# Mixing of expert results a tile later and nearer its use, gathers ahead of quantisation, Gelu table in the last expert tile

## The chip, the cores and the metric

The kernel runs on one core of one Trainium2 chip. The time is that of the whole program on the device in microseconds, from one launch; the median of three runs before the change is 385.16 us.

## The reference, cut to what matters

2048 tokens (32 sequences of 64 steps, 256 numbers each) go through two layers, each a recurrence over the 64 steps and a feed-forward part:

```python
# layer 0
h = tanh(h * (1 - alpha) + sigmoid(h @ Wh.T + z_t @ Wz.T + b) * z_t)   # 64 steps
g = einsum(x, W_A); scores = sqrt(sum(g * g)); top 2 of 8 experts, softmax of the two scores
y = silu(g @ W_B) * (x @ W_up) @ W_down, per chosen expert
x = x + sum(w_e * y_e)
# layer 1
h = tanh(x_t @ Wx + b + h @ Wh)                                        # 64 steps
q(h) = round(h * 127 / max|h|) * max|h| / 127                          # per token
hid = gelu(q(h) @ ternary(w1)); out = x + q(hid) @ ternary(w2)
```

## The kernel before, in words

Tokens lie in order of time: 16 tiles of 128 tokens, each tile being four steps (s = 0 to 3) of all 32 sequences. The program is written by hand, engine by engine; every engine works off its own list in order, and semaphores are the only ties between the lists. A wait at the head of an engine's list holds up all that stands behind it.

After the first recurrence and the choice of experts come 39 expert tiles (`expert_tile`), which store their results to `y_rows` in memory. Then the second recurrence runs: `tanh_tile(k)` on each engine, for k = 0 to 15 and a few more to drain. In step s of tile k

- TensorE does `recur` (L793: 8 matmuls with the high half of the last state; L800: 4 with the low half, which wait for `lo2`) and then other work of neighbouring tiles;
- ScalarE takes the tanh twice, once as fp16 into `h_hi` (L736), once into a bank (L737), then copies, quantises (L723) or takes the Gelu (L711) for other tiles;
- VectorE subtracts (L1673, `h_lo`), then does its share for other tiles.

The other work is a pipeline over tiles. For tile t: POOL gathers the two expert results of each token (`gather_y`, L524) into `ya` and `yb`; VectorE mixes them into the token rows (`combine_first` L1591, `combine_second` L1596) and splits the sum in a high and a low half (`x1_high` L1603, `x1_low` L1607); TensorE transposes these (`x1_transposed` L1063, waits for `x1_split`), ScalarE copies them (`copy_x1t`, L697), TensorE projects them (`x1_project`), and only then can tile t enter the recurrence. Behind the recurrence, tile by tile: `token_major` (L1083), `peak_input`, `scale_input`, `quantise_input`, `hidden` (L1099), `gelu`, `peak_hidden` (L1642), `scale_hidden` (L1651), `quantise_hidden` on POOL (L540), `hq_transposed` (L1108), `down_quantised` (L1116) and `write_out` (L1663).

Where this work stands in the steps is written out. Before the change VectorE mixes tile k+3 in (k,1) and (k,2), takes its high half in (k,3) and its low half in (k+1,1). TensorE transposes tile k+1 in (k,0), first thing behind `recur`. The first tiles are written apart. There are two buffers for `ya` and `yb` each (by parity), so the gather of tile t waits until tile t-2 is mixed (`x1_ready`). In the trace, tiles 6 to 13 of TensorE and ScalarE and 8 to 11 of VectorE are a hardware loop over two tiles.

ScalarE's Gelu needs another table than its Silu; a Gelu of one number per partition, result unused, loads it in step (1,3) (L741).

## Time and profile before

| | |
|---|---|
| median of 3 runs | 385.16 us (385.1 to 385.43) |
| the profiled execution | 385.06 us, its span 383.0 us |
| TensorE matmul busy | 321.4 us, 84% |
| VectorE busy | 265.5 us, 69% |
| ScalarE busy | 233.7 us, 61% |
| POOL busy | 215.8 us, 56% |
| chain that ended last | TensorE 49%, VectorE 9%, ScalarE 4%, DMA 4% |
| second recurrence and what drains behind it | from 283 us to the end |

The page follows one profiled execution. The shares of busy time are means over stages: experts run from about 125 to 283 us, the second recurrence behind them, and the last 18 us drain the pipeline. Ends of matmuls are modelled, so a matmul's cost is read from one start to the next.

### The profile page before, as it was taken

Reading aid. Unit: us, or ns where it says so; the run is one execution under the profiler, and the core shown is the slowest. Engines: PE = TensorE matmul, PEld = TensorE weight load, DVE = VectorE, ACT = ScalarE, POOL = GpSimd, SP = SyncE. Lnnn points to the kernel's source line nnn. Section 1 sums busy time; section 2 is a strip of 40 time slices with the busy share of each in tenths; the row PEclk is TensorE's granted clock in tenths of the full one; section 3 lists DMA queues with packets and bytes.
Section 4 is the critical chain, followed back from the end, with each engine's and each line's share of the span. In section 5 each row is a group of like instructions: output and inputs, shape, how many; then the busy total and the mean of one; then the engine's idle time right before and its main releaser. Section 6 shows DMA issues by size and latency. Waiting matters only on the chain.

```text
span 383.0 us, 11985 instructions
## 1 busy us (share of the span) xinstructions
PE 321.4 (84%) x3816; PEld 228.1 (60%) x3817; DVE 265.5 (69%) x922; ACT 233.7 (61%) x733; POOL 215.8 (56%) x203
## 2 busy tenths in 40 slices
PE   2687777776755789999999999999986989999962
PEld 1444444444433367777777777777775778888831
DVE  5545556568996379587587788663545889999771
ACT  2355666665545646555565655556445889889971
POOL 5639999999923454454545654655106456663230
PEclk9999999999896899999999999999997899999998
DMA  7993174571394132222222332343312122221001
GB/s 211 201 388 126 43 268 163 205 270 44 117 358 146 49 123 90 67 76 82 76 81 75 94 88 80 87 95 70 78 43 75 53 61 87 77 82 56 31 28 41
DMA packets 22536, 42.95 MB, mean 112 GB/s; under 512 B 3986, under 2 KB 14610, under 8 KB 21604
## 3 DMA queue, kind: packets, MB, share of 16 engines
q0 software_dynamic: 6560, 23.17, 20.1%
q1 hardware_dynamic: 15664, 19.31, 15.9%
q8 instruction: 21, 0.34, 0.4%
q14 instruction: 15, 0.12, 0.1%
q10 hardware_dynamic: 276, 0.01, 0.0%
HBM read 28.97 MB, written 13.50 MB: 111 GB/s over the span
## 4 chain that ended last, share of the span: by engine, by line
PE 49%; DVE 9%; ACT 4%; DMA 4%; issue 3%; POOL 1%; POOLq 0%; DVEq 0%; ACTq 0%
PE bank L1001 13%; PE bank L977 13%; PE bank L964 4%; PE bank L989 4%; DMA z_lo<-y_rows,slot_i 3%; PE bank L955 2%; PE bank L1116 2%; DVE peak L1642 2%; PE bank L1099 2%; PE bank L793 2%; PE bank L957 1%; PE bank L800 1%; DMA gs<-gate_rows,row_of_slot 1%; DVE z L1381 1%; ACT z_hi L711 1%
## 5 line engine op out<-in xcount | busy, mean ns | idle before, releaser
L502 POOL DMA_INDIRECT xs<-hs_rows,row_of_slot x39 | 37.0, 948 | 68.7 <-PE bank L957 53.7
L793 PE MATMUL bank<-h_hi,wrec_hi 128*128 128x32 f16 x512 | 43.6, 180 | 29.4 <-ACT h_hi L600 28.1
L793 PEld LDWEIGHTS bank<-h_hi,wrec_hi 128*128 128x128 f16 x512 | 34.2, 97 | 56.0 <-ACT h_hi L600 49.7
L977 PE MATMUL bank<-wup_s,xt 128*128 x234 | 63.1, 379 | 0.0
L1001 PE MATMUL bank<-wdn_s,wrec 128*128 x468 | 57.7, 273 | 0.3 <-ACT wrec L646 0.3
L1001 PEld LDWEIGHTS bank<-wdn_s,wrec 128*128 128x128 f16 x468 | 45.2, 98 | 14.5 <-issue 1.1
L1497 DVE TENSOR_TENSOR wrec<-bank,wrec 128x512 f16<-128x512 f32 x39 | 27.0, 692 | 35.2 <-ACT wrec L646 34.8
L524 POOL DMA_INDIRECT z_lo<-y_rows,slot_i x32 | 32.3, 1008 | 27.5 <-issue 26.4
L505 POOL DMA_INDIRECT gs<-gate_rows,row_of_slot x39 | 37.4, 958 | 11.9 <-issue 11.6
L1236 DVE TENSOR_TENSOR_SCAN bank<-bank,terms 128x128 f32<-128x128 f32 x64 | 27.6, 431 | 22.0 <-ACT bank L596 19.8
L793 PE MATMUL bank<-h_hi,wrec_lo 128*128 128x32 f16 x512 | 42.1, 178 | 0.0
L640 ACT ACTIVATE z_lo<-bank 128x256 f32<-128x256 f32 x39 | 15.0, 384 | 41.1 <-PE bank L1001 41.1
L800 PE MATMUL bank<-h_lo,wrec_hi 128*128 128x32 f16 x512 | 33.6, 180 | 4.5 <-DVE h_lo L1673 3.5
L540 POOL TENSOR_SCALAR z<-z_hi,quant 128x1024 f16<-128x1024 f32 x16 | 17.9, 1119 | 33.1 <-DVE quant L1656 33.1
L654 ACT ACTIVATE xt<-bank 128x512 f16<-128x512 f16 x39 | 23.3, 597 | 17.6 <-PE bank L957 17.6
L793 PEld LDWEIGHTS bank<-h_hi,wrec_lo 128*128 128x128 f16 x512 | 32.6, 98 | 2.2 <-issue 0.3
L600 ACT ACTIVATE h_hi<-bank 128x64 f16<-128x64 f32 x64 | 14.3, 224 | 28.6 <-DVE bank L1236 28.6
L977 PEld LDWEIGHTS bank<-wup_s,xt 128*128 128x128 f16 x234 | 22.9, 98 | 11.0
L646 ACT ACTIVATE wrec<-bank 128x512 f16<-128x512 f32 x39 | 23.3, 598 | 8.2 <-PE bank L989 6.7
L596 ACT ACTIVATE bank<-bank 128x64 f32<-128x64 f32 x64 | 13.3, 208 | 24.4 <-PE bank L800 19.9
L800 PEld LDWEIGHTS bank<-h_lo,wrec_hi 128*128 128x128 f16 x512 | 21.7, 97 | 10.5 <-DVE h_lo L1673 3.8
L1508 DVE TENSOR_TENSOR terms<-terms,bank 128x512 f32<-128x512 f32 x39 | 26.4, 678 | 0.0
(249 smaller groups left out, 937.3 us busy)
## 6 DMA issues: line engine op xcount, KB each, us to landing
y_rows<-z_lo SPq DMA_DIRECT2D x39, 128.0 KB, 1.8
stage<-wup POOLq DMA_DIRECT2D x2, 2048.0 KB, 11.0
gate_rows<-ga_s SPq DMA_DIRECT2D x16, 256.0 KB, 3.0
stage<-wdn POOLq DMA_DIRECT2D x2, 2048.0 KB, 8.8
stage<-wb SPq DMA_DIRECT2D x2, 1024.0 KB, 13.7
hs_rows<-hs_out SPq DMA_DIRECT2D x16, 128.0 KB, 2.4
stage<-w POOLq DMA_DIRECT2D x2, 1024.0 KB, 7.5
stage<-x_tm POOLq DMA_DIRECT2D x1, 2048.0 KB, 14.9
```

The costliest lines, as they stand in the source:

```text
L502: pool.indirect_dma_start(out=xs[par][:, :], out_offset=None, in_=hs_dram[0:tokens, :], in_offset=bass.IndirectOffsetOnAxis(ap=row_of_slot ...
L505: pool.indirect_dma_start(out=gs[par][:, 0:R], out_offset=None, in_=ga_dram[0:tokens * E, :], in_offset=bass.IndirectOffsetOnAxis(ap=row_o ...
L524: pool.indirect_dma_start(out=(ya, yb)[c][par][:, :], out_offset=None, in_=y_dram[0:tiles * P, :], in_offset=bass.IndirectOffsetOnAxis(ap= ...
L646: sc.activation(act_t[:, 0, :, :].rearrange("p k t -> p (k t)"), bank[(7, 3)[par]][:, :], ACT.Copy).then_inc(at_hi_r, 1)
L654: sc.activation(xt[par][:, :, :, :].rearrange("p a k t -> p (a k t)"), bank[0][:, 0:D].bitcast(F16), ACT.Copy).then_inc(xt_ready, 1)
L793: mm(fm(par)[:, ft, cols], w[:, m, kt, fcols], h_hi[pp][:, kt, pcols], start=False, stop=True, skip_group_check=True)
L800: ins = mm(fm(par)[:, ft, cols], wrec_hi[:, m, kt, fcols], h_lo[pp][:, kt, pcols], start=False, stop=True, skip_group_check=True)
L977: ins = mm(bank[4 + par][:, :], xt[par][:, b, kt, :], w_slice(wup_s, a, kt, e), start=kt == 0 and n == 0, stop=kt == KT - 1 and n == 2)
L1001: ins = mm(bank[6][:, 0:D], act_t[:, a, ft, :], w_slice(wdn_s, b, ft, e), start=n == 0, stop=n == len(todo) - 1)
L1236: ve.tensor_tensor_scan(flat(v[:, :, :, :]), flat(gate[:, :, :, :]), flat(terms[:, par, s]), 0.0, ALU.mult, ALU.add).then_inc(v_ready, 1)
L1497: ve.tensor_tensor(act_t[:, 1, :, :].rearrange("p k t -> p (k t)"), bank[(7, 3)[par]][:, :], act_t[:, 0, :, :].rearrange("p k t -> p (k t) ...
L1508: ve.tensor_tensor(act[:, :], silu[:, :], bank[4 + par][:, :], ALU.mult).then_inc(act_r, 1)
```

## The change

It moves work between steps; the operations and their shapes stay the same.

- Mixing: from k = 3, VectorE mixes tile k+2 (both halves) in (k,1), takes its high half in (k,2) and its low half in (k,3). In the first tiles: tile 2 as before, tile 3 in (1,3) and (2,0), tile 4 in (2,2).
- Transposes and projection: tile 3's transposes move from (2,0) to (2,2), tile 4's from (3,0) to (3,1), with their copies on ScalarE; tile 3's projection is all in (2,3). From k = 4, `x1_transposed(k+1)` stays in (k,0).
- Gathers: from k = 2, POOL gathers tile k+3 (before: from k = 1, tile k+4), ahead of `quantise_hidden(k-3)` and not behind it, but for k = 3.
- The unused Gelu that loads the table moves from (1,3) to the last expert tile.
- In tiles 2 and 3, the first step's state goes to bank 6, not 3.

```diff
--- before.py
+++ after.py
@@ -221,7 +221,10 @@
             return bank[b][:, 0:n * P].rearrange("p (k t) -> p k t", k=n)
 
         def state(k, s):
-            b = 3 if s else 2 if isinstance(k, int) and k == 0 else 6
+            if isinstance(k, int) and k in (2, 3):
+                b = 6
+            else:
+                b = 3 if s else 2 if isinstance(k, int) and k == 0 else 6
             return bank[b][:, D:D + KT * BATCH].rearrange("p (k b) -> p k b", k=KT)
 
         def fm16(b, n):
@@ -541,11 +544,13 @@
                                    ).then_inc(hq_ready, 1)
 
             def tanh_tile(k, par):
-                if live(k - 3):
+                if k == 3:
+                    quantise_hidden(0, 0)
+                if k >= 2 and live(k + 3):
+                    gather_y(k + 3, 1 - par, 0)
+                    gather_y(k + 3, 1 - par, 1)
+                if live(k - 3) and k != 3:
                     quantise_hidden(k - 3, 1 - par)
-                if k >= 1 and live(k + 4):
-                    gather_y(k + 4, par, 0)
-                    gather_y(k + 4, par, 1)
 
             gather_y(2, 0, 0, FIRST + 3 * E)
             gather_y(2, 0, 1, FIRST + 3 * E)
@@ -671,6 +676,8 @@
                     act_high(j - 1, 1 - par)
                 if live(j + 2, STILES):
                     copy_in(j + 2, par)
+                if isinstance(j, int) and j == STILES - 1:
+                    sc.activation(warm[:, 2:3], c_round[:, :], ACT.Gelu)
                 if live(j - 1, STILES):
                     store_tile(j - 1, (q - 1) % 4)
 
@@ -737,13 +744,13 @@
                         sc.activation(state(k, s), fm(par)[:, :, cols], ACT.Tanh).then_inc(h2_ready, 1)
                     if isinstance(k, int) and (k, s) == (0, 0):
                         store_tile(STILES - 1, (STILES - 1) % 4)
-                    if isinstance(k, int) and (k, s) == (1, 3):
-                        sc.activation(warm[:, 2:3], c_round[:, :], ACT.Gelu)
                     if s == 0:
                         if live(k - 4):
                             copy_hqt(k - 4, 1)
-                        if live(k + 1):
+                        if live(k + 1) and not (isinstance(k, int) and k in (2, 3)):
                             copy_x1t(k + 1)
+                    if isinstance(k, int) and (k, s) in ((2, 2), (3, 1)):
+                        copy_x1t(k + 1)
                     if s == 1:
                         if live(k - 2):
                             gelu(k - 2, par, 0)
@@ -1128,7 +1135,7 @@
                     if isinstance(k, int) and (k, s) == (0, 0):
                         down(STILES - 1, expert(1))
                     if s == 0:
-                        if live(k + 1):
+                        if live(k + 1) and not (isinstance(k, int) and k in (2, 3)):
                             x1_transposed(k + 1, 1 - par)
                         if live(k - 1):
                             if isinstance(k, int) and k == TILES:
@@ -1136,19 +1143,23 @@
                             token_major(k - 1, 1 - par)
                         if live(k - 2):
                             hidden(k - 2, 0)
+                    if isinstance(k, int) and (k, s) in ((2, 2), (3, 1)):
+                        x1_transposed(k + 1, 1 - par)
                     if s == 1:
                         if live(k - 2):
                             hidden(k - 2, 1)
                         if live(k - 4):
                             down_quantised(k - 4, 0)
                     if s == 2:
-                        if live(k + 1):
+                        if live(k + 1) and not (isinstance(k, int) and k == 2):
                             x1_project(k + 1, 1 - par, 0)
                         if live(k - 3):
                             hq_transposed(k - 3)
                     if s == 3:
                         if live(k - 1):
                             xq_transposed(k - 1)
+                        if isinstance(k, int) and k == 2:
+                            x1_project(k + 1, 1 - par, 0)
                         if live(k + 1):
                             x1_project(k + 1, 1 - par, 1)
                         if live(k - 4):
@@ -1664,7 +1675,7 @@
                                         ALU.mult, ALU.add).then_inc(out_ready, 1)
 
             def tanh_tile(k, par):
-                early = isinstance(k, int) and k < 2
+                at = k if isinstance(k, int) else TILES // 2
                 for s in range(SPT):
                     if live(k):
                         n = SPT * k + s
@@ -1673,6 +1684,11 @@
                         ve.tensor_tensor(h_lo[par][:, :, cols], state(k, s), h_hi[par][:, :, cols],
                                          ALU.subtract).then_inc(lo2, 1)
                     if s == 0:
+                        if at == 2:
+                            combine_second(3, 1)
+                            x1_high(3, 1)
+                        if at == 3:
+                            x1_low(4, 0)
                         if live(k - 3):
                             quantiser_hidden(k - 3, 1 - par)
                         if live(k - 5):
@@ -1680,33 +1696,35 @@
                         if live(k - 1):
                             peak_input(k - 1)
                     if s == 1:
+                        if at == 2:
+                            x1_low(3, 1)
                         if live(k - 1):
                             scale_input(k - 1, 1 - par)
-                        if early:
+                        if live(k + 2) and at not in (1, 2):
                             combine_first(k + 2, par)
                             combine_second(k + 2, par)
-                        if live(k + 2) and not early:
-                            x1_low(k + 2, par)
-                        if live(k + 3) and not early:
-                            combine_first(k + 3, 1 - par)
                     if s == 2:
-                        if early:
-                            x1_high(k + 2, par)
-                            x1_low(k + 2, par)
+                        if at == 0:
+                            x1_high(2, 0)
+                            x1_low(2, 0)
+                        if at == 2:
+                            combine_first(4, 0)
+                            combine_second(4, 0)
                         if live(k - 2):
                             peak_hidden(k - 2, par, 0)
-                        if live(k + 3) and not early:
-                            combine_second(k + 3, 1 - par)
+                        if live(k + 2) and at >= 3:
+                            x1_high(k + 2, par)
                     if s == 3:
+                        if at == 1:
+                            combine_first(3, 1)
                         if live(k - 2):
                             floor_hidden(k - 2)
                             peak_hidden(k - 2, par, 1)
                             scale_hidden(k - 2)
-                        if early and k == 1:
-                            combine_first(4, 0)
-                            combine_second(4, 0)
-                        if live(k + 3) and not (early and k == 0):
-                            x1_high(k + 3, 1 - par)
+                        if at == 2:
+                            x1_high(4, 0)
+                        if live(k + 2) and at >= 3:
+                            x1_low(k + 2, par)
 
             for k in range(8):
                 tanh_tile(k, k % 2)
```

VectorE's list, inside the second recurrence at a tile where nothing is special. First before, from the first half of the mix in step 1 to the next tile's `h_lo`:

```order
L1591 SCALAR_TENSOR_TENSOR wrec<-z_lo,mixw,stage 128x256
L1673 TENSOR_TENSOR h_lo<-bank,h_hi 128x2x32
L1642 TENSOR_REDUCE peak<-z_hi 128x1
L1596 SCALAR_TENSOR_TENSOR stage<-z_lo,mixw,wrec 128x256
L1673 TENSOR_TENSOR h_lo<-bank,h_hi 128x2x32
L1647 TENSOR_SCALAR peak<-peak 128x1
L1642 TENSOR_REDUCE peak<-z_hi 128x1
L1651 SCALAR_TENSOR_TENSOR peak<-peak,c_inv 128x1
L1603 TENSOR_SCALAR x_second<-stage 128x256
L1673 TENSOR_TENSOR h_lo<-bank,h_hi 128x2x32
```

and now, the same steps:

```order
L1602 SCALAR_TENSOR_TENSOR wrec<-z_lo,mixw,stage 128x256
L1607 SCALAR_TENSOR_TENSOR stage<-z_lo,mixw,wrec 128x256
L1684 TENSOR_TENSOR h_lo<-bank,h_hi 128x2x32
L1653 TENSOR_REDUCE peak<-z_hi 128x1
L1614 TENSOR_SCALAR x_second<-stage 128x256
L1684 TENSOR_TENSOR h_lo<-bank,h_hi 128x2x32
L1658 TENSOR_SCALAR peak<-peak 128x1
L1653 TENSOR_REDUCE peak<-z_hi 128x1
L1662 SCALAR_TENSOR_TENSOR peak<-peak,c_inv 128x1
L1618 TENSOR_TENSOR x_second<-stage,x_second 128x256
L1684 TENSOR_TENSOR h_lo<-bank,h_hi 128x2x32
```

L1591 is `combine_first` (now L1602), L1596 `combine_second` (L1607), L1603 `x1_high` (L1614), L1607 `x1_low` (L1618), L1642 the maximum of the hidden values (L1653). `combine_second` has moved one step forward, `x1_high` one forward, and `x1_low`, which stood in step 1 of the next tile, now stands in step 3, the last row before the next tile's `h_lo`. A row of TensorE in the next tile's step 0 waits for it.

POOL's list at the start of the second recurrence, before:

```order
L524 DMA z_lo<-y_rows,slot_i 128x256 x10
L540 TENSOR_SCALAR z<-z_hi,quant 128x1024
L524 DMA z_lo<-y_rows,slot_i 128x256 x2
L540 TENSOR_SCALAR z<-z_hi,quant 128x1024
L524 DMA z_lo<-y_rows,slot_i 128x256 x2
L540 TENSOR_SCALAR z<-z_hi,quant 128x1024
```

and now:

```order
L527 DMA z_lo<-y_rows,slot_i 128x256 x8
L543 TENSOR_SCALAR z<-z_hi,quant 128x1024
L527 DMA z_lo<-y_rows,slot_i 128x256 x4
L543 TENSOR_SCALAR z<-z_hi,quant 128x1024
L527 DMA z_lo<-y_rows,slot_i 128x256 x2
L543 TENSOR_SCALAR z<-z_hi,quant 128x1024
```

L524 (now L527) is `gather_y`, two to a tile; L540 (L543) is `quantise_hidden`. The list before gathers tiles 2 to 6 ahead of the first quantisation, the new one 2 to 5, then 6 and 7, and from there each pair stands ahead of its quantisation.

ScalarE's list at the end of the expert tiles, before:

```order
L664 ACTIVATE terms<-bank 128x512
L646 ACTIVATE wrec<-bank 128x512
L640 ACTIVATE z_lo<-bank 128x256
L646 ACTIVATE wrec<-bank 128x512
L736 ACTIVATE h_hi<-bank 128x2x32
```

and now:

```order
L669 ACTIVATE terms<-bank 128x512
L651 ACTIVATE wrec<-bank 128x512
L680 ACT_TABLE_LOAD
L680 ACTIVATE warm<-c_round 128x1
L645 ACTIVATE z_lo<-bank 128x256
L651 ACTIVATE wrec<-bank 128x512
L743 ACTIVATE h_hi<-bank 128x2x32
```

The table load and the unused Gelu (`warm`) now stand behind `act_high` of expert tile 37 (L646, now L651) and ahead of that tile's result copy (L640, now L645).

## Rows read from the trace of the kernel before

**Rows 1.** Chain of waits, 278 to 345 us: start, length, what.
```profile
289.14 2.75 DMA z_lo<-y_rows,slot_i
...
293.80 1.28 ACT L741
...
304.67 4.80 DMA z_lo<-y_rows,slot_i
```

**Rows 2.** Timeline of VectorE, early tiles: start, length, engine, line, operation [idle before].
```profile
288.63 0.22 DVE L1673 TENSOR_TENSOR h_lo<-bank,h_hi 128x64 f16<-128x64 f32 x1 [0.73 <-ACT bank L737]
...
289.58 0.23 DVE L1673 TENSOR_TENSOR h_lo<-bank,h_hi 128x64 f16<-128x64 f32 x1 [0.40 <-ACT bank L737]
...
291.92 0.48 DVE L1591 SCALAR_TENSOR_TENSOR wrec<-z_lo,mixw,stage 128x256 f32<-128x256 f32 x1 [1.74 <-DMA z_lo<-y_rows,slot_i]
...
294.48 0.48 DVE L1591 SCALAR_TENSOR_TENSOR wrec<-z_lo,mixw,stage 128x256 f32<-128x256 f32 x1 [0.44 <-DMA z_lo<-y_rows,slot_i]
...
295.00 0.48 DVE L1596 SCALAR_TENSOR_TENSOR stage<-z_lo,mixw,wrec 128x256 f32<-128x256 f32 x1
...
304.89 0.21 DVE L1673 TENSOR_TENSOR h_lo<-bank,h_hi 128x64 f16<-128x64 f32 x1
...
307.08 0.23 DVE L1673 TENSOR_TENSOR h_lo<-bank,h_hi 128x64 f16<-128x64 f32 x1 [0.22 <-ACT bank L737]
```

**Rows 3.** Timeline of TensorE, tiles 1, 5 and 6.
```profile
288.91 0.27 PE L800 MATMUL bank<-h_lo,wrec_hi 128*128 128x32 f16 x4
...
316.31 0.38 PE L1063 MATMUL bank<-ident,x_second 128*128 128x128 f16 x4
...
316.80 0.59 PE L1099 MATMUL bank<-w_q,wrec 128*128 128x512 f16 x2
...
317.43 0.25 PE L800 MATMUL bank<-h_lo,wrec_hi 128*128 128x32 f16 x4
...
321.08 0.38 PE L1063 MATMUL bank<-ident,wrec 128*128 128x128 f16 x4
```

**Rows 4.** Timeline of VectorE, steps (5,3) to (6,1).
```profile
315.75 0.23 DVE L1673 TENSOR_TENSOR h_lo<-bank,h_hi 128x64 f16<-128x64 f32 x1
...
316.81 0.28 DVE L1603 TENSOR_SCALAR wrec<-stage 128x256 f16<-128x256 f32 x1
...
318.10 0.23 DVE L1673 TENSOR_TENSOR h_lo<-bank,h_hi 128x64 f16<-128x64 f32 x1
...
318.61 0.41 DVE L1607 TENSOR_TENSOR wrec<-stage,wrec 128x256 f16<-128x256 f32 x1
```

**Rows 5.** Timeline of ScalarE, last expert tiles.
```profile
279.32 0.62 ACT L646 ACTIVATE wrec<-bank 128x512 f16<-128x512 f32 x1
281.70 0.38 ACT L640 ACTIVATE z_lo<-bank 128x256 f32<-128x256 f32 x1 [1.77 <-PE bank L1001]
```

**Rows 6.** Groups by line, ScalarE, 265 to 383 us: busy, mean ns | idle before.
```profile
L711 ACT ACTIVATE z_hi<-bank,deq 128x512 f32<-128x512 f32 x32 | 21.7, 681 | 0.7 <-PE bank L1099 0.7
...
L697 ACT ACTIVATE wrec<-bank 128x512 f16<-128x512 f16 x16 | 9.5, 594 | 0.0
...
L723 ACT ACTIVATE wrec<-bank,c_round,peak 128x256 f16<-128x256 f32 x16 | 8.5, 534 | 0.2 <-DVE peak L1636 0.2
```

**Rows 7.** Chain of waits, late tiles.
```profile
355.71 0.23 PE bank L1063 x4
```

**Rows 8.** Busy time by stretch; PEclk is the granted clock.
```profile
core 0: us, PE busy (x) PEld busy (x) DVE busy (x) ACT busy (x) POOL busy (x), PEclk, DMA share, GB/s
85.00:90.00 5.00, 3.78 (x55) 2.21 (x55) 4.11 (x19) 3.10 (x13) 4.91 (x2) 1.00 0.20 72
290.00:292.00 2.00, 0.90 (x19) 0.62 (x17) 0.26 (x3) 0.80 (x3) 1.39 (x3) 0.99 0.28 82
292.00:294.00 2.00, 0.89 (x12) 0.89 (x13) 1.84 (x6) 0.54 (x3) 0.83 (x2) 0.50 0.45 131
296.00:298.00 2.00, 2.00 (x19) 0.90 (x17) 0.67 (x4) 0.87 (x4) 1.38 (x2) 0.50 0.27 76
```

## The prediction

> **What bounds the kernel now.** I read the kernel from the end backwards, because the diff touches only the last expert tile and the second recurrence, some 100 us of a 383.0 us span. I write (k, s) for step s of token tile k, and h_lo(k, s) for VectorE's subtraction that closes the step; 64 of them, in the rows of L1673, are a clock for this stage.
>
> First the chain of waits. Its long pieces there are a gather of expert results (2.75 us, and later 4.80 us) and a table load of ScalarE (1.28 us) [rows 1]. The gathers have a place in the step clock: tile 3's results are mixed from 291.92, after VectorE had idled 1.74 us, and between h_lo(4,1) at 307.08 and the mix at 309.47 (304.67 + 4.80) the same happens with tile 7's [rows 1, 2]. The table load stands between (1,3) and (2,0). So the first four tiles lose time to waits, and those waits are what the change can remove.
>
> Then the timeline of single instructions from tile 5 on, where nothing waits for a transfer. TensorE issues the four transposes of x1 (L1063) at 316.31 and the next tile's at 321.08: one tile is 4.77 us. All its matmuls between follow each other by their own length (0.49 us for eight 128-column ones, 0.63 for two wide ones and eight narrow ones, in the piece shown) [rows 3]. Summed over a tile they are 1.20 (recurrence) + 0.77 (projection) + 0.25 + 0.24 + 0.87 (up) + 0.11 + 0.45 + 0.87 (down), my sum of start distances, which is 4.76: TensorE is full. VectorE is nearly full too. So from tile 4 on any wait at the head of TensorE's queue is added to the time: there is no slack on that engine to swallow it.
>
> **What the change removes and adds, part by part.** The expert stage before ends as it did, with one exception, the Gelu table. It is loaded behind the copy that starts at 279.32 and ends at 279.94; ScalarE then waits 1.77 us for a matmul before it goes on at 281.70 [rows 5]. The load took 1.28 us [rows 1] and its dummy Gelu 0.20: 1.48 fit in 1.77, so I take 0 there, and 1.3 us leave (1,3). I know of no reason for a gain in the expert stage; if the engine had to empty first, up to 1 us would be lost. The Trainium skill ("ScalarE: Activation LUTs", What `ACT_TABLE_LOAD` costs) gives a switch as about 1283 ns of load and 1380 ns of drain. The load agrees with the 1.28 us of this trace; the drain does not show, for the load starts at 293.80, at the end of the activation before it. By the page the switch would overrun the gap by about 0.9 us, and the result would be that much later.
>
> Early tiles, from h_lo(1,1) = 289.58 [rows 2], which nothing has moved yet. A bare step takes 0.95 us (288.63 to 289.58). (1,2) no longer mixes tile 3: 290.5. (1,3): 291.5. Only here does mixing begin, and the gather lands at 291.92 as before, since it waits for the last store and not for the change: (2,0) at 292.5. (2,1): 293.7 (second half of the mix, high half and a maximum on VectorE, 1.2 us). (2,2): 294.7. (2,3) is long: ScalarE now has two tanhs (0.26 together), the x1 copy, the quantised input and a Gelu in one step, 0.26 + 0.59 + 0.53 + 0.68 by their means [rows 6] less about 0.1 of overlap each, 1.7 us; VectorE has 1.7 as well (mix of tile 4 and a 0.6 us maximum). 296.4. (3,0) 1.25: 297.65. (3,1) 0.95: 298.6. (3,2) has mix 5, 1.4: 300.0. (3,3) 1.3: 301.3. Before, h_lo(3,3) was at 304.89 [rows 2]. Gain: 3.6 us. Bounds 2.6 and 4.4, from a gather of 4.80 us instead of 2.75 at tile 5, and from (2,3) at 1.25 us. The gathers stand a tile further ahead of their use and no longer behind quantise_hidden on POOL, except that tile 6's comes behind the first one: issued near 301, needed near 305; with 4.80 us it is 0.8 late, with 3.5 us it is not; I put 0.1 in the sum. The wait for tile 7's gather goes: 1.4 us, contained in the cycle below.
>
> **The new wait.** From k = 3 the low half of x1 (x1_low of tile k+2) is VectorE's last work in (k,3); before it stood in (k,1). Its reader is x1_transposed, TensorE's first work behind recur in the following step, (k+1,0), one step later instead of three. Work it out from h_lo(k-1,3) = 0. VectorE reaches the slot behind scale_hidden at 1.06 (315.75 to 316.81); x1_low takes 0.42; from a VectorE end to the matmul that waited for it are 0.06 us (288.63 + 0.22 to 288.91) [rows 2 to 4]. The transposes start at 1.54. Before, they started at 0.56 (316.31). TensorE stands still for 0.98, and behind its waiting transpose are queued token_major, hidden and the matmuls of (k,1), which the whole recurrence waits for.
>
> The cycle that results, all from [rows 2 to 4]: 1.54 to the transposes; 0.49 + 0.63 = 1.12 to the low matmuls of (k,1); 0.67 from these through both tanhs to h_lo(k,1) (317.43 to 318.10): 3.33. Before, this took 2.35. (k,1) to (k,2): VectorE now does both halves of the mix there, 0.51 to the slot, 0.52 from one to the other (294.48 to 295.00, it waits for the first), 0.39 for the second: 1.42; TensorE alone would need 1.16. (k,2) to (k,3): VectorE is lighter (0.93), and TensorE needs 0.28 to the low matmuls and 0.67 to h_lo: 0.95. Sum 5.70 us for a tile, against 4.77, and against 4.9 to 5.2 in tiles 8 to 11, where hardware loops run. Those loops' extra 0.15 to 0.45 us sit at the tile's end and would mostly lie beside the new wait; I add 0.2 for all.
>
> The waits are eleven (transposes of tiles 5 to 15, in k = 4 to 14). From h_lo(3,3) to the last of them: after, 301.3 + 1.54 + 10 x 5.70 = 359.84; before, the last transposes stood at 355.71 [rows 7]. That is +4.1, with 0.2 and 0.1 from above +4.4, less 0.1 as tile 14 has no mix: +4.3. From there on nothing is changed, so the end moves by as much. The profiled execution took 385.06 us with its 383.0 span, 0.1 below the median of 385.16, so both give the same: 385.06 + 4.3 = 389.4 us.
>
> Bounds of it: early gain 2.6 to 4.4, cycle 5.62 (1.54 + 3.42 of TensorE's own work + 0.67, if VectorE's 1.42 costs nothing) to 5.85 (loops not hidden, gather late). This gives 387.7 to 391.9.
>
> **Rivals.** *A, the wait is absorbed* (not slower): if TensorE arrives at the transposes later anyway, or if the time lost in (k,0) returns in the three steps after it, the tile stays at 4.77, and only the gains remain. Then the last transposes would be at 301.3 + 0.56 + the 50.3 of before less 1.5 of gather waits, 350.6, and the time 380.0. For it: VectorE is then the partner with slack, and a scheduler of steps often hides such a wait. Against it: [rows 3] show TensorE without a gap, so nothing can return. It decides for "not slower" from the point where the wait costs under 0.45 us a tile instead of 0.93 (about 5 us of gains over 11 waits).
>
> *B, the clock falls* (still slower). After 2.2 us without a matmul the granted clock fell from 1.00 to 0.50, from 2.4 to 1.2 GHz, and stayed there past 296 us [rows 8]. Eleven new gaps of 0.98 us might do that again. At 1.2 GHz the maxima of a tile's 3.5 us of dense filler double; three such tiles give +10, 399 us. Against it: from 85 to 90 us TensorE was busy 76% at clock 1.00 although its recurrence waits in every step too [rows 8], and here it would be busy 4.77 of 5.70, 84%. The Trainium skill ("TensorE: Matmul & The Clock Gate", A second HAM failure mode: psum-queue depth-cycling) says that frequent short idling between groups of matmuls makes the clock alternate between its two levels; by that rule B would come true.
>
> *C, half comes back*: the wait is real, but the early gain is 4.4, tile 14 and the loop tiles lose only 0.5 each as their old extra time hides in it; 385.06 - 0.8 + 11 x 0.93 - 5.1 - 5 x 0.4 = 387.4.
>
> **How the numbers follow.** Forecast 0.70, A 0.12, B 0.05, C 0.13. A measurement of this kernel tells 0.2% (0.8 us) from no change. A is faster: 0.12. Forecast, B and C are slower, but for 0.03 of C, whose low edge reaches into the 0.8 us: same 0.03, slower 0.85. The likeliest case's own range is 387.7 to 391.9. A and B lie far off with 0.17 together, C's middle is inside. I give 386.8 to 391.9.
>
> **What would show it.** In the profile after: TensorE idle of about 0.9 us before L1070 (the transposes' new line), eleven times, released by VectorE's x1_low; h_lo distances of 1.4, 1.9, 1.4, 0.95 us within a tile; no ScalarE wait behind the table load at 280 us, no VectorE wait for gathers but a possible one at tile 6; h_lo(3,3) near 301.3. I am wrong if the tile distance of the transposes stays below 5.2 us, if the clock is under 1.00 between 303 and 360, or if h_lo(3,3) lies over a microsecond off.

## The result and the profile after

The change makes the kernel slower. Four executions of the kernel after have a median of 393.63 us (392.29 to 395.3), four of the kernel before on the same chip 385.3 us (385.1 to 385.79): ratio 1.0186, 95% interval 1.0141 to 1.0231 (the quotient of the two medians is 1.022, inside it). The interval leaves out 1, so after is slower; whether by 2% it leaves open. Forecast were 389.4 us with a range of 386.8 to 391.9: the direction came true, the amount did not. The profiled execution of after is the slowest of its four, 395.3 us with a span of 393.2 us, against 385.06 and 383.0.

The times of `h_lo` (L1673 before, L1684 after) are the clock of this stage, as in the prediction, and divide the difference of the two spans:

| stretch | before, us | after, us | measured | forecast |
|---|---|---|---|---|
| start to `h_lo(0,0)` | 283.58 | 287.84 | +4.26 | 0 |
| to `h_lo(3,3)` | 21.31 | 17.98 | -3.33 | -3.6 |
| tile 4 | 6.12 | 6.41 | +0.29 | -0.3 |
| tiles 5 to 14 | 48.76 | 57.73 | +8.97 | +8.3 |
| tile 15 | 4.76 | 4.77 | 0 | 0 |
| behind `h_lo(15,3)` | 18.47 | 18.47 | 0 | 0 |

(The forecast column is the prediction's working put on these borders. It adds up to +4.4, not to its +4.3: the prediction measured against 355.71, where the chain of waits enters tile 15's transposes, but the first of them started at 355.56.) So the recurrence lost 5.94 us, 1.6 more than the +4.3 that was forecast, and the profiled execution reached the recurrence 4.26 us late, which the forecast did not have at all.

**The new wait.** The waits of after, 287 to 370 us, TensorE for `x1_low`: us in total, times, longest.

```profile
PE bank L1070 <- DVE x_second L1618: 4.9, 6, 1.0
PE bank L1070 <- DVE wrec L1618: 3.6, 5, 0.8
```

Eleven waits, as forecast, 0.77 us each as the view counts them (forecast about 0.9). Before, TensorE had no wait there [rows 3]. This is what one looks like on TensorE, tile 5 to 6; the bracket is the idle time ahead of the row and who ended it:

```profile
318.46 0.25 PE L807 MATMUL bank<-h_lo,wrec_hi 128*128 128x32 f16 x4
319.53 0.40 PE L1070 MATMUL bank<-ident,x_second 128*128 128x128 f16 x4 [0.82 <-DVE x_second L1618]
...
319.98 0.59 PE L1106 MATMUL bank<-w_q,wrec 128*128 128x512 f16 x2
...
320.62 0.25 PE L807 MATMUL bank<-h_lo,wrec_hi 128*128 128x32 f16 x4
...
325.23 0.40 PE L1070 MATMUL bank<-ident,wrec 128*128 128x128 f16 x4 [0.74 <-DVE wrec L1618]
```

The transposes (L1070) stand still 0.82 us, and behind them stands everything up to the low matmuls of the next step (L807 at 320.62), although those need nothing of `x1_low`. VectorE over the same time, which answers to [rows 4]:

```profile
317.93 0.23 DVE L1684 TENSOR_TENSOR h_lo<-bank,h_hi 128x64 f16<-128x64 f32 x1
...
318.13 0.68 DVE L1653 TENSOR_REDUCE peak<-z_hi 128x1 f32<-128x512 f32 x1
318.85 0.22 DVE L1662 SCALAR_TENSOR_TENSOR peak<-peak,c_inv 128x1 f32<-128x1 f32 x1
318.98 0.42 DVE L1618 TENSOR_TENSOR x_second<-stage,x_second 128x256 f16<-128x256 f32 x1
319.32 0.22 DVE L1684 TENSOR_TENSOR h_lo<-bank,h_hi 128x64 f16<-128x64 f32 x1
...
321.28 0.22 DVE L1684 TENSOR_TENSOR h_lo<-bank,h_hi 128x64 f16<-128x64 f32 x1 [0.67 <-ACT bank L744]
...
322.71 0.22 DVE L1684 TENSOR_TENSOR h_lo<-bank,h_hi 128x64 f16<-128x64 f32 x1
...
323.71 0.22 DVE L1684 TENSOR_TENSOR h_lo<-bank,h_hi 128x64 f16<-128x64 f32 x1
```

From the step's `h_lo` (317.93) it is 1.05 us to `x1_low` (forecast 1.06) and 1.60 to the transposes (1.54). The steps are 1.39, 1.96, 1.43 and 1.00 us (forecast 1.4, 1.9, 1.4, 0.95). The chain of waits names the same loop; at the last transposes it runs through the maximum, `scale_hidden` and `x1_low`:

```profile
364.26 0.22 DVE h_lo L1684
364.48 0.06 DVE peak L1658
364.54 0.60 DVE peak L1653
365.14 0.03 issue
365.17 0.22 DVE peak L1662
365.39 0.34 DVE x_second L1618
365.73 0.05 issue
365.78 0.40 PE bank L1070 x4
```

On TensorE of before the same transposes started 10.22 us earlier:

```profile
355.56 0.38 PE L1063 MATMUL bank<-ident,x_second 128*128 128x128 f16 x4
```

At `h_lo(15,3)` it is the 4.26 + 5.94 = 10.20 us of the table.

**The early tiles.** VectorE of after, which answers to [rows 2]:

```profile
287.84 0.23 DVE L1684 TENSOR_TENSOR h_lo<-bank,h_hi 128x64 f16<-128x64 f32 x1
...
296.13 0.49 DVE L1602 SCALAR_TENSOR_TENSOR wrec<-z_lo,mixw,stage 128x256 f32<-128x256 f32 x1 [0.15 <-DMA z_lo<-y_rows,slot_i]
...
303.57 0.75 DVE L1602 SCALAR_TENSOR_TENSOR wrec<-z_lo,mixw,stage 128x256 f32<-128x256 f32 x1
...
305.82 0.23 DVE L1684 TENSOR_TENSOR h_lo<-bank,h_hi 128x64 f16<-128x64 f32 x1
```

The waits of 1.74 and 0.44 us for gathers have shrunk to one of 0.15. The first half of tile 5's mix, at 303.57, took 0.75 us and not 0.48: POOL's first quantisation ran from 302.92 to 304.05 beside it. The granted clock, which was 0.99 in 290 to 292 and 0.50 in 292 to 294 before [rows 8], does not fall any more (what of the gain is due to this no run separates); groups of rows 8 in after, early and in the cycle (the granted clock is the column behind POOL's):

```profile
core 0: us, PE busy (x) PEld busy (x) DVE busy (x) ACT busy (x) POOL busy (x), PEclk, DMA share, GB/s
...
292.00:294.00 2.00, 1.57 (x37) 1.32 (x38) 0.87 (x5) 1.19 (x5) 1.55 (x2) 1.00 0.14 37
296.00:298.00 2.00, 2.00 (x38) 1.21 (x34) 1.75 (x6) 1.07 (x6) 0.85 (x1) 1.00 0.42 123
...
310.00:320.00 10.00, 8.01 (x151) 6.92 (x149) 9.15 (x33) 8.03 (x27) 5.56 (x6) 1.00 0.22 66
```

**The table load**, ScalarE of after, against [rows 5]:

```profile
284.21 1.28 ACT L680 ACT_TABLE_LOAD   x1
285.50 0.20 ACT L680 ACTIVATE warm<-c_round 128x1 f32<-128x1 f32 x1
285.96 0.38 ACT L645 ACTIVATE z_lo<-bank 128x256 f32<-128x256 f32 x1 [0.25 <-PE bank L1008]
```

It fits with 0.25 us to spare (forecast 1.77 - 1.48 = 0.29), so it costs nothing there.

### The profile page after: what moved, and what is told of

Read it like the earlier page. It is cut to its first block, busy times and chain, and to the rows that moved or that the text cites. A ratio compares the mean times of both kernels' runs of the same rounds, so it can differ in the third digit from the quotient of the medians.

```text
span 393.2 us, 11979 instructions
## 1 busy us (share of the span) xinstructions
PE 325.4 (83%) x3816; PEld 230.5 (59%) x3817; DVE 270.4 (69%) x922; ACT 236.5 (60%) x733; POOL 215.7 (55%) x203
## 4 chain that ended last, share of the span: by engine, by line
PE 47%; DVE 14%; ACT 5%; issue 3%; DMA 1%; POOLq 0%; POOL 0%; DVEq 0%; ACTq 0%
PE bank L1008 13%; PE bank L984 12%; PE bank L971 4%; PE bank L996 4%; DVE peak L1653 4%; PE bank L962 2%; DVE h_lo L1684 2%; PE bank L1106 2%; PE bank L800 2%; PE bank L1070 1%; DVE wrec L1602 1%; PE bank L964 1%; ACT z_hi L718 1%; DMA gs<-gate_rows,row_of_slot 1%; PE bank L807 1%
## 5 line engine op out<-in xcount | busy, mean ns | idle before, releaser
L984 PE MATMUL bank<-wup_s,xt 128*128 x234 | 64.1, 384 | 0.0
L527 POOL DMA_INDIRECT z_lo<-y_rows,slot_i x32 | 32.0, 1000 | 42.8 <-issue 24.2
L645 ACT ACTIVATE z_lo<-bank 128x256 f32<-128x256 f32 x39 | 15.0, 384 | 39.6 <-PE bank L1008 39.6
L807 PE MATMUL bank<-h_lo,wrec_hi 128*128 128x32 f16 x512 | 33.6, 180 | 1.5
L543 POOL TENSOR_SCALAR z<-z_hi,quant 128x1024 f16<-128x1024 f32 x16 | 18.0, 1123 | 24.0 <-DVE quant L1667 23.3
L651 ACT ACTIVATE wrec<-bank 128x512 f16<-128x512 f32 x39 | 23.3, 598 | 8.2 <-PE bank L996 6.7
L1267 DVE TENSOR_TENSOR h_lo<-bank,h_hi 128x64 f16<-128x64 f32 x64 | 14.3, 224 | 17.4 <-ACT bank L606 15.8
```

The source lines that it names most:

```text
L527: pool.indirect_dma_start(out=(ya, yb)[c][par][:, :], out_offset=None, in_=y_dram[0:tiles * P, :], in_offset=bass.IndirectOffsetOnAxis(ap= ...
L651: sc.activation(act_t[:, 0, :, :].rearrange("p k t -> p (k t)"), bank[(7, 3)[par]][:, :], ACT.Copy).then_inc(at_hi_r, 1)
L807: ins = mm(fm(par)[:, ft, cols], wrec_hi[:, m, kt, fcols], h_lo[pp][:, kt, pcols], start=False, stop=True, skip_group_check=True)
L984: ins = mm(bank[4 + par][:, :], xt[par][:, b, kt, :], w_slice(wup_s, a, kt, e), start=kt == 0 and n == 0, stop=kt == KT - 1 and n == 2)
```

## Where the expert stage lost 4.26 us

Nothing that the change moves lies before 284 us. Two places hold most of it. At the start VectorE took long over two small operations, of after:

```profile
9.75 1.07 DVE L1224 TENSOR_TENSOR terms<-h,leak 128x64 f32<-128x64 f32 x1
...
11.61 1.39 DVE L1233 TENSOR_SCALAR col_e<-col_p,col_e 128x128 f16<-128x128 f16 x1
```

and of before:

```profile
9.48 0.23 DVE L1213 TENSOR_TENSOR terms<-h,leak 128x64 f32<-128x64 f32 x1
...
10.50 0.24 DVE L1222 TENSOR_SCALAR col_e<-col_p,col_e 128x128 f16<-128x128 f16 x1
```

In after POOL splits a weight at the same time. That split waits for the weight's transfer and began 0.9 us earlier (9.70, before 10.60):

```profile
9.70 1.05 POOL L422 TENSOR_SCALAR wa_s<-stage 128x1024 f16<-128x1024 f32 x1 [1.04 <-DMA stage<-wa]
10.83 2.12 POOL L464 TENSOR_TENSOR wa_s<-stage,wa_s 128x1024 f16<-128x1024 f32 x1
```

The two VectorE rows end 0.07 and 0.05 us behind POOL's; the first recurrence begins at 13.04 us in place of 10.78, +2.26. The second place is the first expert tiles, where the granted clock came back from 0.50 to 1.00 later in after (1.2 and 2.4 GHz). Busy time by stretch, first of before, then of after:

```profile
128.00:132.00 4.00, 2.24 (x13) 1.18 (x13) 1.03 (x3) 2.69 (x8) 1.89 (x2) 0.98 0.14 41
132.00:136.00 4.00, 2.77 (x17) 1.60 (x18) 3.32 (x13) 2.54 (x8) 2.83 (x3) 1.00 0.51 161
```

```profile
128.00:132.00 4.00, 2.56 (x14) 1.43 (x12) 1.35 (x4) 2.63 (x9) 1.20 (x2) 0.50 0.14 41
132.00:136.00 4.00, 3.60 (x13) 1.50 (x13) 0.43 (x2) 1.32 (x3) 1.25 (x2) 0.65 0.15 41
```

On VectorE, between the gate rows (`gh_s`) of the first and second expert tile 5.05 us pass there, before 3.68: +1.4. The rest, 0.6, is spread. Whether any of this belongs to the change was a question for experiments.

## The experiments

My theory: the recurrence's loss is the one wait, and the rest is the execution, not the kernel. Rivals: mixing later is costly by itself (VectorE's load, not the wait); the change makes the expert stage late; the table load costs there.

**The Gelu table alone**, in the kernel before.

```diff
+                if isinstance(j, int) and j == STILES - 1:
+                    sc.activation(warm[:, 2:3], c_round[:, :], ACT.Gelu)
...
-                    if isinstance(k, int) and (k, s) == (1, 3):
-                        sc.activation(warm[:, 2:3], c_round[:, :], ACT.Gelu)
```

> The kernel before with one part of the change alone: the unused Gelu, and with it the table load, stands in the last expert tile. Theory (the load hides in ScalarE's 1.77 us of waiting): the first h_lo of the second recurrence stays where it was relative to the expert tiles (3.51 us after the last-but-one group of L1001 starts, 280.07 to 283.58 before), and the time falls by 0.9 to 1.3 us, as tile 4's gather at 294.48 takes part of the 1.28 us. Rival (the switch has to drain the engine first): the expert stage ends 0.9 us later and the time stays within 0.4 us. A second thing to read: if the late start seen in the changed kernel (first h_lo at 287.84, not 283.58) belongs to this part of the change, it appears here too, as +2 to +4 us.

Measured: 385.49 us (383.13 to 386.7, 12 executions) against 386.09 of before on the same chip, ratio 0.9984 [0.9955, 1.0012]. The recurrence of its profiled execution took 78.59 us from `h_lo(0,0)` to `h_lo(15,3)` against 80.95, more than one load is worth. The first `h_lo` came 3.51 us behind the last-but-one group of L1001, as the theory said, so the load costs nothing in the expert stage; but it came at 286.04, 2.46 us later than in before's first profile, which the expectation would have put down to this part of the change. The repeat of before, further down, says otherwise. I looked at the same kernel once more:

> The kernel of e1 once more, for a second profile. In e1 the recurrence was 2.36 us shorter than in the kernel before, of which 1.3 us in tile 4, where the wait for tile 7's gather had gone, but the median of its runs was only 0.6 us lower. Theory (the part of the change acts the same in every execution, and the medians differ less because of the early part of the program): the recurrence takes 78.6 us again to 0.2. Rival (whether tile 7's gather comes in time is a matter of the single execution): tile 4 takes 6.1 us and the recurrence near 80 us.

Measured: 79.99 us. The two differ in tile 7's gather: in the second it was waited for,

```profile
310.04 0.48 DVE L1591 SCALAR_TENSOR_TENSOR wrec<-z_lo,mixw,stage 128x256 f32<-128x256 f32 x1 [1.33 <-DMA z_lo<-y_rows,slot_i]
```

in the first the same row starts at 309.72 without idle time ahead of it.

So the table's move is worth 0.8 to 1.0 us of recurrence (79.99 against 80.79 and 80.95 in two profiles of before; forecast 1.3), and the 1.4 us between its own two profiles, 1.2 of them in tile 4, is the luck of one transfer. The median's gain, 0.6 us, is inside its interval.

**Only `x1_low` late**, mixing as before: the wait without the rest.

```diff
-                        if live(k + 2) and not early:
+                        if live(k + 2) and not early and isinstance(k, int) and k == 2:
                             x1_low(k + 2, par)
...
+                        if live(k + 2) and not early and not (isinstance(k, int) and k == 2):
+                            x1_low(k + 2, par)
```

> The kernel before, in which only x1_low moves, from (k,1) to the end of (k,3), that is to the step ahead of the transposes that read it; mixing stays three tiles ahead. Theory (the wait of TensorE's queue for x1_low is the cost): transposes 1.74 us behind h_lo(k-1,3) (0.20 more than in the changed kernel, as x1_high stands in the same step), a tile takes 5.85 us, the time is 394 to 396 us. Rival (the cost of the changed kernel is in the mixing of both halves in one step or in the gathers): 385 to 387 us.

Measured: 398.24 us (396.24 to 398.86), ratio 1.0295 [1.0249, 1.0342], above the expected 394 to 396. The median is 12 us above before's; the recurrence took 91.12 us, 10.2 more than in before's first profile. So much does one instruction in another place cost, eleven times. One of its transposes on TensorE:

```profile
321.58 0.39 PE L1063 MATMUL bank<-ident,x_second 128*128 128x128 f16 x4 [1.09 <-DVE x_second L1607]
```

The wait is longer than in after (1.09 us here; 0.69 to 0.82 in after from tile 5 on), since `x1_high` of the next tile stands ahead of it in the same step, and tiles 4 to 12 take 5.90 to 5.98 us.

**`x1_low` a step earlier**, in (k,2), the rest as in after: the change without the wait.

```diff
                             x1_high(k + 2, par)
+                            x1_low(k + 2, par)
...
-                        if live(k + 2) and at >= 3:
-                            x1_low(k + 2, par)
```

> The changed kernel, in which only x1_low moves, from the end of (k,3) to (k,2), behind x1_high. Theory: TensorE no longer waits for it; the tile is then set by VectorE's 1.42 us in (k,1) and by TensorE's work, 4.8 to 5.0 us instead of 5.78; the second recurrence from first to last h_lo takes 78 to 79.5 us (86.9 in the changed kernel, 80.95 before); the time is 383 if the program starts as before and up to 386 if it keeps the changed kernel's late start. Rival (the later mixing itself costs): the tile stays above 5.3 us and the time above 389.

Measured: 385.5 us (384.64 to 387.37, leaving out one of twelve executions that took 896.08), ratio 0.9986 [0.996, 1.0012]. TensorE does not wait at the transposes any more, and they are 5.0 us apart:

```profile
320.69 0.38 PE L1070 MATMUL bank<-ident,wrec 128*128 128x128 f16 x4
...
325.73 0.39 PE L1070 MATMUL bank<-ident,x_second 128*128 128x128 f16 x4
```

That settles the cause: with the wait 5.94 us of recurrence are lost, without it 0.66 are gained (80.29 against 80.95). The rival has a share too, and the expected 4.8 to 5.0 us a tile and 78 to 79.5 us in all were missed. A tile is 5.04 to 5.08 us here where no loop runs, not 4.77: behind `h_lo(k,2)` VectorE now has a maximum, the high and the low half, and the step takes 1.38 us (318.82 to 320.20). This order of VectorE's work costs 0.3 us a tile even without the wait: tiles 5 to 14 take 51.52 us, 2.76 more than before, and this uses up most of the early gain.

**POOL's first split waits for VectorE**, the rest as in after: no overlap at the start.

```diff
             pool.wait_ge(s_stage[0], 16)
+            pool.wait_ge(v_ready, 1)
```

> The changed kernel with one wait added at the very start: POOL splits the weights wa only after VectorE's first scan of the first recurrence. Theory (in the changed kernel's profile VectorE's operations at 9.75 and 11.61 us take 1.07 and 1.39 us instead of 0.23 and 0.24, as they stand behind POOL's split, which began 0.9 us earlier than in the kernel before): these are short again, the first scan starts near 11 instead of 13.04 us, the time is about 391.3 us and its runs lie within 1 us of each other. Rival (the late start has another cause, such as the clock of TensorE around 130 us or the arrival of inputs): the first scan still is late or the runs still spread over 3 us, and the time stays near 393.6.

Measured: 392.96 us (391.1 to 393.94), ratio 1.0167 [1.0129, 1.0206]. In its profile the two operations took their short time again, 0.23 and 0.24 us, the first recurrence began at 11.04 us and the second at 284.52. The latter took 86.86 us, as in after, so the loss there does not depend on the start. Of the expectation only the short operations and the first scan came true: the runs still lie 2.8 us apart and the time is not 391.3. The two ratios, 1.0186 and 1.0167, do not tell the guard from nothing.

**The kernel before, unchanged, once more with a profile.**

> The kernel before, unchanged, for one more profile. Theory (the late start of the expert stage is a matter of the single execution, of how VectorE meets POOL's first split and of when TensorE's clock comes back near 130 us): the second recurrence from first to last h_lo takes 80.95 us again to 0.1, and the first h_lo lies anywhere from 283.5 to 287. Rival (the kernel before always starts as in its first profile, and the changed code is what delays the start): the first h_lo is at 283.6 to within 0.3 us.

Measured: 387.8 us, span 385.9. Its second recurrence began at 286.61, 3.03 us later than in the first profile of the same kernel, and took 80.79 us (80.95). The clock was late here too:

```profile
128.00:132.00 4.00, 2.56 (x11) 1.24 (x10) 1.03 (x3) 2.37 (x6) 1.89 (x2) 0.50 0.11 33
132.00:136.00 4.00, 2.75 (x15) 1.35 (x13) 0.71 (x3) 1.29 (x4) 0.78 (x1) 0.71 0.05 8
```

and its matmuls in these tiles were longer, two of L964 1.03 us in place of 0.60. So before has this lateness as well.

**The kernel after, unchanged, once more with a profile**, the counterpart.

> The changed kernel once more, for a second profile. Theory (the recurrence is the same in every execution, the early part is not): recurrence 86.9 us to 0.1, tile 4 at 6.4 us with its combine_first at 1.2 us beside POOL's quantisation; the first h_lo anywhere from 284.5 to 288. Rival (the changed kernel always starts late): first h_lo at 287.8 to within 0.3 us.

Measured: 391.84 us, span 389.8. The second recurrence began at 284.42, 3.4 us earlier than in after's first profile, 0.84 later than in before's; the overlap at the start was absent (first scan at 11.00; 13.04 in after's first profile, 10.78 in before's) and the clock was back by 128 to 132:

```profile
128.00:132.00 4.00, 2.56 (x18) 1.40 (x15) 1.03 (x3) 2.37 (x6) 1.89 (x2) 0.91 0.10 33
```

The recurrence took 86.87 us against 86.89. With two profiles of each kernel: before 283.58 and 286.61 to the recurrence, after 284.42 and 287.84, so either may come first; and 80.95 and 80.79 against 86.89 and 86.87 in it. In the recurrence the change is worth +5.9 to +6.1 us, and the start of the recurrence moves by some 3 us between executions of one kernel.

The other traces bear this out. In all twelve profiles here, of whatever kernel, 151.30 to 151.42 us pass from the second expert tile's gate row to the first `h_lo` of the second recurrence, so neither the change nor the table load delays that part. What differs lies ahead of it. In six profiles the granted clock was 0.50 from 128 to 132 us, the first two gate rows were 5.05 to 5.68 us apart, and the first `h_lo` came at 286.0 to 287.8; in the other six it was 0.83 to 0.98, they were 3.68 to 3.72 us apart, and it came at 283.6 to 285.0. Both kernels have profiles in both groups. For the executions without a profile an estimate can be made: the recorded span, less the kernel's recurrence and the 18.5 us behind it. It puts the first `h_lo` at 284.8 to 287.8 in after's four, at 282.5 to 287.9 in the 46 of before (medians 284.5 and 284.7 of the two series), and at 283.7 to 286.4, median 284.6, in the eleven of the kernel with `x1_low` a step earlier, which is after in all that lies ahead of the recurrence. The latest median, 286.6, has the kernel with only `x1_low` late, whose start is before's. So no run shows that the change makes the stage late; after's four executions, median 286.2, were late ones.

**Gathers ahead of the first quantisation too** (k = 3), the rest as in after; this is for tile 4, which was 6.41 us in after and not 5.7.

```diff
-                if k == 3:
-                    quantise_hidden(0, 0)
                 if k >= 2 and live(k + 3):
...
-                if live(k - 3) and k != 3:
+                if live(k - 3):
```

> The changed kernel without its one exception on POOL: tile 6's gather is issued ahead of the first quantisation too. Theory (tile 4's 6.41 us are the new cycle of 5.71 and 0.7 us of waiting for that gather): tile 4 takes 5.7 us, the second recurrence 86.1 to 86.3 us instead of 86.9, the time falls by 0.6 to 0.7 against the changed kernel, so it stands at 5.2 to 6.4 over the kernel before. Rival (the gather is not what tile 4 waits for, or the first quantisation is now late by as much): the recurrence stays at 86.7 to 87.5 us.

Measured: 391.48 us (390.92 to 393.16), ratio 1.016 [1.012, 1.0199]; recurrence 86.25 us, tile 4 5.71 us. In after the first half of the mix took 1.23 us,

```profile
309.61 1.23 DVE L1602 SCALAR_TENSOR_TENSOR wrec<-z_lo,mixw,stage 128x256 f32<-128x256 f32 x1
```

while POOL quantised:

```profile
309.45 1.12 POOL L543 TENSOR_SCALAR z<-z_hi,quant 128x1024 f16<-128x1024 f32 x1
```

With the gathers first POOL's row begins at 304.98 and ends at 306.10, so the mix at 306.39 has its usual length:

```profile
306.39 0.47 DVE L1600 SCALAR_TENSOR_TENSOR wrec<-z_lo,mixw,stage 128x256 f32<-128x256 f32 x1
```

So not a late gather made tile 4 long, as the theory had it, but the order of POOL's list, which put a quantisation beside the mix; the expected numbers came true for another reason. The overlap of tile 5's mix did not go: at 300.25 it took 0.97 us beside the first quantisation (299.83), in after 0.75. The 0.6 us of the profile are less than the medians can tell apart.

**The early order of after, the later order of before.** Tiles 2 to 5 are mixed as in after (tile 5's low half a step earlier), tile 6 is caught up from (3,3) to (4,1), and from then on all stands as before, with POOL's whole list as before.

```diff
-                if k >= 2 and live(k + 3):
-                    gather_y(k + 3, 1 - par, 0)
...
+                if k >= 1 and live(k + 4):
+                    gather_y(k + 4, par, 0)
...
+                        if at == 4:
+                            combine_second(6, 0)
...
+                        if live(k + 2) and at >= 4:
+                            x1_low(k + 2, par)
+                        if live(k + 3) and at >= 4:
+                            combine_first(k + 3, 1 - par)
...
+                        if live(k + 3) and at >= 4:
+                            combine_second(k + 3, 1 - par)
...
+                        if at == 3:
+                            combine_first(6, 0)
+                        if live(k + 3) and at >= 4:
+                            x1_high(k + 3, 1 - par)
```

> A version from the findings: tiles 2 to 5 mixed late as in the changed kernel, then mixing catches up (tile 6 in (3,3), (4,0) and (4,1)) and runs three tiles ahead as in the kernel before, x1_low three steps ahead of its transposes; POOL's list as in the kernel before; the Gelu in the last expert tile. Theory: from first h_lo to h_lo(3,3) 18.3 us (17.98 in the changed kernel, 21.31 before), tile 4 5.2 to 5.6 us, tiles from 5 on 4.77 to 5.2 us as before; the whole recurrence 77 to 78 us, 3 to 4 less than before; ratio to the kernel before 0.990 to 0.993. Rival (VectorE has no room to catch up, or tile 7's and 8's gathers come late): tiles 4 and 5 give back 2 us or more and the recurrence takes 79 us or more.

Measured: 383.69 us (381.95 to 385.09, 12 executions) against 386.27 of before on the same chip, ratio 0.9933 [0.991, 0.9956]. This version beats both kernels, before by 0.4 to 0.9%. Its recurrence took 77.58 us, within the expected 77 to 78, though tile 4 took 5.71 and not 5.2 to 5.6; its transposes follow at the old distance of 4.76 us (316.52 to 321.28), without a wait.

The recurrence gained 3.37 us over before; the medians say 2.6 (1.7 to 3.5 by the interval).

**The same with POOL's guard** of the split.

```diff
             pool.wait_ge(s_stage[0], 16)
+            pool.wait_ge(v_ready, 1)
```

> The version e8 with POOL's split of wa held until VectorE's first scan. Theory: the second recurrence takes the same as in e8; the first scan starts at 11.1 us at the latest, and where executions of e8 meet the split they lose up to 2.3 us that this one does not, so its median is 0.3 to 1.2 us lower than e8's. Rival (the spread comes from TensorE's clock near 130 us alone): same median to within 0.3 us and the same spread.

Measured: 384.01 us (381.81 to 385.0, 12 executions), ratio 0.9936 [0.991, 0.9963]. The guard brings nothing that the medians show (0.3 us more, expected 0.3 to 1.2 less; both spread over 3.1 to 3.2 us). So the 2.26 us at the start are no usual cost of after: its second profile had none of it, and the second profile of the Gelu kernel, which is before in all of its start, began its first scan at 12.06 in place of 10.78.

## Why the prediction was right in direction and wrong in amount

The median is 4.2 us above the forecast: 1.6 in the recurrence, where the mechanism was right and sizes were short, and 2.6 in the stage ahead of it, which the prediction put at 0.

- *"The expert stage before ends as it did":* the step that failed, and the largest error. It is true of the kernel and false of an execution. The sum was made against one execution that reached the recurrence at 283.58; two profiled executions of before reached it at 283.58 and 286.61, two of after at 284.42 and 287.84, and by the estimate above after's four lie around 286.2, 2.6 us behind the 283.58 of the sum. The base was thin as well: 385.16 us was a median of three; in the two later series of runs the kernel before had 386.09 (383.99 to 387.76) and 386.27 (384.42 to 389.42), each over 23 executions, and only 13 of these 46 lie below 385.16. With the recurrence's measured +5.9 the forecast would have been 391.1 us on the old base and 392.0 to 392.2 on these two; after's second profiled execution took 391.84. Against 23 executions of before the kernel with the guard, otherwise after, was 1.0167 [1.0129, 1.0206], +6.4 us (5.0 to 8.0), which holds the +5.9.
- *The wait at the head of TensorE's list:* right, in count, place, releaser and loop. Made alone it costs 10.2 us of recurrence, taken out of after it gives 6.6 us back.
- *The cycle of 5.70 us:* right where no hardware loop runs (5.70, 5.71 and 5.70 us in tiles 5, 13 and 14; 5.78 in 12), a little low in tiles 6 to 11 (5.70 to 5.92). I had given 0.2 us for all of it and 0.1 back for tile 14, which stayed at 5.70; together that was 0.6 us short.
- *The early gain:* 3.33 us for 3.6, nearly right. Step (3,2), with tile 5's mix beside POOL's first quantisation, took 1.69 us for 1.4, and (2,3) 1.98 for 1.7. Of the parts the table load was worth 0.8 to 1.0 and not 1.3.
- *Tile 4:* mis-sized, 6.41 us for 5.8. I feared a late gather and put 0.1 us in for it; in its place the mix took 1.23 us and not 0.48 beside POOL's quantisation, an overlap that the prediction did not look for.
- *The table load in the expert stage at 0:* right, 0.25 us to spare.
- *The sum:* 0.15 us short, as 355.71 was taken for the start of transposes that began at 355.56.
- *Rival A, the wait is absorbed:* wrong, nothing came back in the steps behind it. *Rival C, half comes back:* wrong, the tiles in VectorE's loop lost 0.7 to 0.9 us each, the others 0.8 to 1.0.
- *Rival B, the clock falls:* wrong. With eleven idles of 0.7 to 1.0 us and TensorE busy 80% (8.01 of 10 us from 310 to 320) the granted clock was 1.00 in each stretch from 303 to 370 us. So the rule of the Trainium skill that I weighed for it ("TensorE: Matmul & The Clock Gate", A second HAM failure mode: psum-queue depth-cycling) did not come true here.

Open: why the clock returns early or late near 130 us, from one execution of a kernel to the next, was not settled; no experiment held that stage's load fixed. The series ran on several chips and whether chips differ in it was not separated; but 23 executions of before spread by 3.8 us on one chip and by 5.0 us on another. Nor was it looked into why tiles 6 and 8 to 12 took 5.77 to 5.92 us in after and not 5.70.

## What to carry to other kernels

Where engines work off lists in order, do not ask only how long a moved instruction takes but who reads its result first, and what is queued behind that reader: 0.42 us of VectorE, put into the last slot before a full TensorE in eleven tiles, cost 10 us of recurrence alone. Where a stage has no slack, later and nearer to use is dear; where it waits for transfers anyway, as in the first four tiles, it is free, and the two can be mixed at a border. Before a forecast of 1% is made in absolute time, look at how far executions of the unchanged kernel scatter, for the base can err by more than the change.

## What the runs showed of the hardware

- Some of VectorE's operations ended only behind the POOL operation that had begun ahead of them: the mix took 1.23 us for 0.48 beside a quantisation of 1.12, `terms` 1.07 for 0.23 beside a split of 1.05, and `col_e`, a 16-bit operation with one large input, 1.39 for 0.24 beside a split of 2.12. The distance was the same each time: the mix ended 0.27 or 0.28 us behind POOL's end in ten overlaps of seven profiles, whether it had taken 0.75, 0.97 or 1.23 us, and `col_e` 0.04 to 0.05 us behind it in six profiles, at lengths from 0.30 to 1.39. The wait is inside the instruction's duration, and no idle bracket shows it. The Trainium skill ("SBUF — State Buffer", SBUF: two separate sides) calls the port pair that VectorE and GpSimd share an exclusive lock held for the whole instruction; the traces agree, with these numbers. The run with the gathers first took one such overlap away and made another longer.
- A load of ScalarE's table took 1.28 us and began 0.01 to 0.02 us behind the end of the activation ahead of it, at both of its places.
- The granted clock in 128 to 132 us was 0.98 and 0.50 in two profiled executions of the kernel before, and 0.50 and 0.91 in two of after; those with 0.50 reached the second recurrence 3.0 and 3.4 us later than the others, of which 2.0 us in the kernel before (5.68 for 3.68) and 1.4 in after (5.05 for 3.69) lie between the first and the second expert tile's gate rows, where the clock was the lower one.
